# Text tokens gathered and normed in two halves, weights loaded early, image norm in half-steps beside the encoder

**Profiler page.** One profiled execution on the slowest core, in us unless ns is written; L12 is line 12 of the kernel. 1 busy time (PEld: TensorE's weight loads), 2 busy tenths in 40 slices (PEclk: granted clock), 3 DMA queues, 4 the chain that ended last, 5 costly groups with the idle time before them and its releaser, 6 DMA issues.

```text
span 737.6 us, 32558 instructions
## 1 busy us (share of the span) xinstructions
PE 599.0 (81%) x11870; PEld 517.2 (70%) x11870; DVE 501.9 (68%) x3749; ACT 315.6 (43%) x1954; POOL 78.7 (11%) x251
## 2 busy tenths in 40 slices
PE   6996879999999999999997566776776777677763
PEld 5765669999999999999986455555565555555542
DVE  5774777778777777777776556665665666566664
ACT  2675445555555555555554233333333333333330
POOL 7755000000000000000000010011011011101101
PEclk9998555555555555555555555555555555555555
DMA  8990000000000000000000000000000000000000
GB/s 320 398 371 1 3 3 4 2 0 0 0 0 0 0 0 0 0 0 0 0 2 3 2 1 1 0 0 0 0 0 0 0 0 0 0 0 0 1 1 22
DMA packets 5458, 20.97 MB, mean 28 GB/s; under 512 B 2593, under 2 KB 2595, under 8 KB 3238
## 3 DMA queue, kind: packets, MB, share of 16 engines
q1 hardware_dynamic: 3846, 19.64, 7.0%
q0 software_dynamic: 768, 0.53, 0.2%
q10 hardware_dynamic: 800, 0.20, 0.1%
HBM read 19.98 MB, written 0.39 MB: 28 GB/s over the span
## 4 chain that ended last, share of the span: by engine, by line
issue 85%; PE 6%; POOL 5%; DVE 2%; DMA 1%; POOLq 1%; ACT 1%; SPq 0%; DVEq 0%
POOL rt L452 2%; PE p_b L464 1%; PE p_a L464 1%; PE zA L464 1%; POOL ru L452 1%; PE p_x L464 1%; DMA X<-xg 1%; POOL rstd L452 1%; PE zB L464 1%; DVE qsum L953 1%; POOLq L451 1%; PE p_x L512 0%; DVE beats L1262 0%; PE p_small L464 0%; ACT qk L791 0%
## 5 line engine op out<-in xcount | busy, mean ns | idle before, releaser
L901 ACT ACTIVATE p_x<-G 128x8 f32<-128x8 f32 x576 | 103.8, 180 | 218.7 <-DVE G L1139 218.7
L1152 DVE TENSOR_TENSOR ha<-osc,p_x 128x8 f16<-128x8 f32 x576 | 93.7, 163 | 94.0 <-ACT p_x L901 93.9
L1133 DVE SCALAR_TENSOR_TENSOR prod<-G 128x16 f32<-128x16 f32 x576 | 101.1, 176 | 80.3 <-ACT G L896 77.8
L464 PE MATMUL zA<-ha,Ua 128*128 128x8 f16 x1152 | 113.2, 174 | 50.1 <-DVE ha L1152 45.7
L464 PEld LDWEIGHTS zA<-ha,Ua 128*128 128x128 f16 x1152 | 81.0, 104 | 83.2 <-DVE ha L1152 73.8
L896 ACT ACTIVATE G<-zA 128x24 f32<-128x24 f32 x384 | 73.2, 191 | 128.8 <-PE zA L464 127.2
L464 PE MATMUL zA<-ha,Ul 128*128 128x8 f16 x1152 | 105.6, 168 | 0.0
L1139 DVE SCALAR_TENSOR_TENSOR G<-prod 128x8 f32<-128x8 f32 x576 | 95.9, 166 | 6.6
L1145 DVE TENSOR_SCALAR osc<-G 128x8 f32<-128x8 f32 x576 | 94.8, 165 | 0.0
L464 PE MATMUL zA<-hb,Ua 128*128 128x8 f16 x1152 | 92.6, 174 | 0.6 <-DVE hb L1158 0.2
L464 PEld LDWEIGHTS zA<-ha,Ul 128*128 128x128 f16 x1152 | 85.4, 108 | 0.0
(11 more groups left out here) (255 smaller groups left out, 1818.9 us busy)
## 6 DMA issues: line engine op xcount, KB each, us to landing
X<-xg SPq DMA_DIRECT2D x8, 1024.0 KB
XT<-xt SPq DMA_DIRECT2D x8, 1024.0 KB, 12.4
ca<-packa SPq DMA_DIRECT2D x1, 1024.0 KB, 17.2
ca<-packa SPq DMA_DIRECT2D x1, 978.5 KB, 16.3
ca<-packa SPq DMA_DIRECT2D x1, 264.5 KB, 2.9
emb<-table,hidx POOLq DMA_INDIRECT x16
out<-fin SPq DMA_DIRECT2D x2, 96.0 KB, 1.9
out<-fin ACTq DMA_DIRECT2D x2, 96.0 KB, 1.9
```

Of the source, the lines that this page charges most:

```text
L464: return pe.matmul(o, l, r, start=start, stop=stop, skip_group_check=True)
L901: act.activation(tc[d], G[d][:, 1 - par, 0, :], ACT.Tanh, scale=0.5).then_inc(L["tanhc"][d], 1)
L1133: v.scalar_tensor_tensor(prod[d][:, :, :], G[d][:, par, 2:4, :], 1.0, G[d][:, par, 0:2, :], ALU.add, ALU.mult).then_inc(L["prod"][d], 1)
L1152: v.tensor_tensor(ha[d][:, :], osc[d][:, :], tc[d], ALU.mult).then_inc(L["ha"][d], 1)
```

**Old kernel.**

- time, median of 3 runs: 739.43 us (739.21 to 739.71)
- profiled execution: time / span: 739.52 us / 737.6 us
- mean granted TensorE clock: 0.546
- busy: PE / DVE / ACT / POOL: 599.0 / 501.9 / 315.6 / 78.7 us
- hardware transfers q1: 19.64 MB

**Reference program.**

```python
def tokens_of_image(x, Wq, bq, Wk, bk, Wv, bv, Wo, bo):      # x: 8, 64, 64, 64; 8x8 windows, 8 heads
    q = x.reshape(b, d, gw, GS, gh, GS).mean(axis=(3, 5))
    ...
    scores = jnp.einsum('bhqd,bhkd->bhqk', qp, kp) / jnp.sqrt(jnp.float32(dh))
    attn = jax.nn.softmax(scores, axis=-1)
    ctx = jnp.einsum('bhqk,bhkd->bhqd', attn, vp)
    ...
    return q + ctx @ Wo.T + bo                                  # 8, 64 tokens, 64

def tokens_of_text(x, shared_embedding, hash_weights_table):  # x: 8, 128 integers
    hw = hash_weights_table[x]
    hashes = (a * x[..., None] + b) % P % M + IC
    ...
    embs = shared_embedding[hashes]
    return jnp.einsum('bsh,bshe->bse', hw, embs)              # 8, 128 tokens, 64

h = concatenate([tokens_of_image, tokens_of_text], axis=1)    # 8, 192 tokens, 64
h = h + attn(layernorm(h))     # a forward and a backward LSTM (hidden 128) over the 192 tokens;
                               # their last states are the input of a decoder LSTM of 192 steps; @ Wo + bo
h = h + ffn(layernorm(h))      # the upper half of the tokens by a router weight through a GELU MLP
```

**Change tried.** The first small memsets of GpSimd move behind the late half of the text, so that the hash begins earlier. The gathers go from the last chunk to the first, with a semaphore for each half, and the text is weighted, summed and centred in two halves. Its variances, roots (Newton's steps) and scaling go from GpSimd to VectorE, inside the strip loop. The encoder's and the decoder's weights are loaded between the pixels of the first strips and split into high and low parts in the first rounds of the loop, and no longer beside the first encoder chunk. The norm of the last two image chunks is done one chunk at a time in half-step slots, with its Newton steps on GpSimd. The splitting of the normed text into high and low parts moves from GpSimd to ScalarE and VectorE, behind the transposes. `keep_clock` stays as it is.

```diff
+        LATE = range(EARLY, IMG_CHUNKS)
+        def decoder_weights(part):
+            return ((A("Ud"), Ua[:, 1024:1536], Ul[:, 1024:1536], 1),
+                    (ca[:, PA["Wd0"][0]:PA["Wd1"][1]], Wda[:, :], Wdl[:, :], 2))[part]
...
             pixels(1)
+            sp.dma_start(ca[:, PA_STRIP:PA_ENC], packa[:, PA_STRIP:PA_ENC]).then_inc(s_ce, 16)
             sp.dma_start(cc[:, :], packc).then_inc(s_cc, 16)
             pixel_rows(0)
+            pixels(2)
+            sp.dma_start(ca[:, PA_ENC:PA_DEC], packa[:, PA_ENC:PA_DEC]).then_inc(s_cd, 16)
             sp.dma_start(cb[:, :], packb).then_inc(s_cb, 16)
-            for n in range(2, STRIPS):
+            pixel_rows(1)
+            for n in range(3, STRIPS):
                 pixels(n)
                 pixel_rows(n - 1)
-                if n == STRIPS - 1:
-                    sp.dma_start(ca[:, PA_STRIP:PA_ENC], packa[:, PA_STRIP:PA_ENC]).then_inc(s_ce, 16)
             pixel_rows(STRIPS - 1)
-            sp.dma_start(ca[:, PA_ENC:PA_N], packa[:, PA_ENC:PA_N]).then_inc(s_cd, 16)
+            sp.dma_start(ca[:, PA_DEC:PA_N], packa[:, PA_DEC:PA_N]).then_inc(s_cl, 16)
...
-            for d in range(2):
-                pool.memset(G[d][:, :, 0:4, :], 0.0).then_inc(L["gates"][d], 1)
...
-            for k in range(TXT_CHUNKS):
+            for k in reversed(range(TXT_CHUNKS)):
+                landed = S["gath_late"] if k >= TXT_CHUNKS // 2 else S["gath_early"]
                 for h in range(2):
                     pool.indirect_dma_start(
                         out=emb[:, h, k, :], out_offset=None, in_=table,
                         in_offset=bass.IndirectOffsetOnAxis(ap=hidx[:, h * B + k:h * B + k + 1], axis=0)
-                    ).then_inc(S["gath"], 16)
+                    ).then_inc(landed, 16)
                 pool.indirect_dma_start(
                     out=hwt[:, k, :], out_offset=None, in_=hashw,
                     in_offset=bass.IndirectOffsetOnAxis(ap=widx[:, k:k + 1], axis=0)
-                ).then_inc(S["gath"], 16)
-            pool.wait_ge(S["gath"], 3 * TXT_CHUNKS * 16)
-            for h in range(2):
-                pool.tensor_tensor(emb[:, h, :, :], emb[:, h, :, :],
-                                   hwt[:, :, h:h + 1].broadcast_to([128, TXT_CHUNKS, D]), ALU.mult).then_inc(S["txt"], 1)
-            pool.wait_ge(S["txt"], 2)
-            pool.tensor_tensor(txt[:, :, :], emb[:, 0, :, :], emb[:, 1, :, :], ALU.add).then_inc(S["txt"], 1)
...
+                ).then_inc(landed, 16)
+            half = TXT_CHUNKS // 2
+            def text_centred(n, j):
+                c = slice(j * half, j * half + half)
+                def each(ap):
+                    return ap[:, c].rearrange("p (b o) -> p b o", o=1).broadcast_to([128, half, D])
+                for h in range(2):
+                    pool.tensor_tensor(emb[:, h, c, :], emb[:, h, c, :],
+                                       hwt[:, c, h:h + 1].broadcast_to([128, half, D]), ALU.mult).then_inc(S["tmul"], 1)
+                pool.wait_ge(S["tmul"], 2 * n + 2)
+                pool.tensor_tensor(txt[:, c, :], emb[:, 0, c, :], emb[:, 1, c, :], ALU.add).then_inc(S["txt"], 1)
+                pool.wait_ge(S["tsum"], n + 1)
+                pool.tensor_scalar(tmean[:, c], tmean[:, c], 1.0 / D, None, ALU.mult).then_inc(S["tmean"], 1)
+                pool.wait_ge(S["tmean"], n + 1)
+                pool.tensor_tensor(txtn[:, c, :], txt[:, c, :], each(tmean), ALU.subtract).then_inc(S["tcen"], 1)
+                pool.wait_ge(S["tcen"], n + 1)
+                pool.tensor_tensor(txt_sq[:, c, :], txtn[:, c, :], txtn[:, c, :], ALU.mult).then_inc(S["tsq"], 1)
+            pool.wait_ge(S["gath_late"], 3 * half * 16)
+            text_centred(0, 1)
+            for d in range(2):
+                pool.memset(G[d][:, :, 0:4, :], 0.0).then_inc(L["gates"][d], 1)
+                pool.memset(G[d][:, :, 4, :], 0.0).then_inc(L["ogate"][d], 1)
+                pool.memset(ha[d][:, :], 0.0).then_inc(L["ha"][d], 1)
+                pool.memset(hb[d][:, :], 0.0).then_inc(L["hb"][d], 1)
+            pool.memset(three_half[:, :], 1.5).then_inc(S["memset"], 1)
+            pool.memset(i_three[:, :], 1.5).then_inc(S["memset"], 1)
+            pool.memset(ones16[:, :], 1.0).then_inc(S["memset"], 1)
+            pool.memset(xn[:, :], 1.0).then_inc(S["memset"], 1)
+            pool.memset(XC[:, :], X_SCALE).then_inc(S["memset"], 1)
+            pool.wait_ge(S["gath_early"], 3 * half * 16)
+            text_centred(1, 0)
+            pool.wait_ge(s_cl, 16)
...
+            late = rcol[:, EARLY:IMG_CHUNKS]
+            pool.wait_ge(S["memset"], 6)
+            pool.wait_ge(S["iseed"], 3)
+            for r in range(3):
+                for m, (o, a, b, op) in enumerate(((irt[:, :], late, late, ALU.mult),
+                                                   (iru[:, :], irt[:, :], vhalf[:, EARLY:IMG_CHUNKS], ALU.mult),
+                                                   (irt[:, :], iru[:, :], i_three[:, :], ALU.add),
+                                                   (late, irt[:, :], late, ALU.mult))):
+                    pool.tensor_tensor(o, a, b, op).then_inc(S["inewton"], 1)
+                    pool.wait_ge(S["inewton"], 4 * r + m + 1)
...
-            def text_raw():
-                pe.wait_ge(S["txt"], 3)
-                pe.wait_ge(S["qm"], STRIPS)
-                pe.wait_ge(S["qk"], STRIPS)
...
+            def text_raw(n, j):
+                pe.wait_ge(S["txt"], n + 1)
+                if n == 0:
+                    pe.wait_ge(S["qk"], STRIPS)
+                else:
+                    pe.wait_ge(S["qm"], STRIPS)
+                for k in range(4 * j, 4 * j + 4):
+                    last = pe.transpose(tt_bank[j][0:D, (k % 4) * 128:(k % 4) * 128 + 128], txt[:, k, :], A("ident"))
                 last.then_inc(S["tt_mm"], 1)
-            def text_normal():
-                pe.wait_ge(S["txtn"], 4)
-                pe.wait_ge(S["exp"], STRIPS)
-                pe.wait_ge(S["pt"], STRIPS)
-                for j in (1, 0):
-                    for k in range(4 * j, 4 * j + 4):
-                        last = pe.transpose(tn_bank[j][:, (k % 4) * 128:(k % 4) * 128 + 128],
-                                            txt2[:, k, :, :].rearrange("p i d -> p (i d)"), A("ident"))
-                    last.then_inc(S["tn_mm"], 1)
+            def text_normal(n, j):
+                pe.wait_ge(S["txtn"], n + 1)
+                pe.wait_ge(S["exp"] if j == 1 else S["pt"], STRIPS)
+                for k in range(4 * j, 4 * j + 4):
+                    last = pe.transpose(tn_bank[j][:, (k % 4) * 128:(k % 4) * 128 + 128],
+                                        txt2[:, k, :, :].rearrange("p i d -> p (i d)"), A("ident"))
+                last.then_inc(S["tn_mm"], 1)
...
+                if i == 5:
+                    pe.wait_ge(S["sq"], 1)
+                    variances(0, EARLY, p_cen[:, 256:258])
...
                 elif i == 5:
-                    pe.wait_ge(S["sq"], 1)
-                    variances(0, EARLY, p_cen[:, 256:258])
-                    text_raw()
+                    text_raw(0, 1)
                 elif i == 6:
-                    pe.wait_ge(S["tnewton"], NEWTON)
+                    text_raw(1, 0)
+                    pe.wait_ge(S["tnewton"], TEXT_NEWTON)
                     spread_roots(0, EARLY, troot[:, TXT_CHUNKS:TXT_CHUNKS + EARLY], p_cen[:, 256:512])
-                    text_normal()
-            def last_chunk(u):
-                if u == 3:
-                    pe.wait_ge(S["h1"], STRIPS)
-                    centre(EARLY, IMG_CHUNKS, p_b)
-                elif u == 5:
-                    pe.wait_ge(S["sq"], 2)
-                    variances(EARLY, IMG_CHUNKS, p_t)
-                elif u == 13:
-                    pe.wait_ge(S["root"], ROOTS)
-                    spread_roots(EARLY, IMG_CHUNKS, rcol[:, EARLY:IMG_CHUNKS], p_t)
+                    text_normal(0, 1)
+            text_normal(1, 0)
+            def beside(hs):
+                for c in LATE:
+                    if hs == 4 + 2 * (c - EARLY):
+                        pe.wait_ge(S["h1"], STRIPS)
+                        centre(c, c + 1, p_b)
+                    elif hs == 12 + 2 * (c - EARLY):
+                        pe.wait_ge(S["sq"], 1 + IMG_CHUNKS - EARLY)
+                        variances(c, c + 1, p_t)
+                    elif hs == 22 + 2 * (c - EARLY):
+                        pe.wait_ge(S["inewton"], 12)
+                        spread_roots(c, c + 1, rcol[:, c:c + 1], p_t)
...
+                act.activation(txt_cols(XK, slice(0, 128), j), tn_bank[j][:, :], ACT.Copy, scale=X_SCALE).then_inc(S["xk_txt"], 1)
...
+                if i == -2:
+                    act.wait_ge(s_ce, 16)
+                    scaled(WK[:, :], A("Wx2"), 2, W_SCALE, S["wk"])
...
+                    roots(1, 0, EARLY, p_cen[:, 256:512])
+                    text_high(1)
...
+                elif i == -2:
```

(220 more changed lines are left out.)

58 lines of the change are left out of this document (removed).

**Effect.** About level: a run takes 0.22% more time than it did.

The kernel after takes 741.88 us (median of 20 executions, 739.36 to 743.08); the kernel before, beside it, takes 739.60 us (738.95 to 741.46). The ratio is 1.0022, with a 95% interval of 1.0014 to 1.0030: slower, by 1.6 us as the ratio has it and by 2.3 us between the medians. Before, the profiled execution was at its median.

A forecast was written before the change was run, and what follows sets the result against it. The prediction took saturated transfers in the strip loop and, at the front's end, TensorE's wait for GpSimd's text norm to set the time. Start, front, cooling and first encoder chunk: 739.4 + 0 + 1 - 4.5 = 735.9 us, range 729 to 741.

The forecast's parts named there:

- the front as long as before or 1 us longer: Strip loop and text norm: the wait removed and the strips' lateness cancel, so the front changes by 0 or 1 us worse.
- The strips late by 6 to 6.5 us, and 1 us more if TensorE cools: Strip loop: early weights and decoder splits delay strips after strip 3 by 6 to 6.5 us; cooling adds 1 us.
- forecast 4.4 us late: Strip loop: early weights, 1.8 MB at 406 GB/s ahead of strip 3's pixels, take about 4.4 us.
- the forecast 2: Strip loop: VectorE's low parts of the decoder weights, between strip 3's group sum and the maxima, take about 2 us.
- The moved text norm worth 6.5 us: End of the front: text norm moved ahead onto VectorE removes TensorE's wait for GpSimd, about 6.5 us.
- The first encoder chunk 4.5 us shorter: First encoder chunk: of 6.5 us lost to decoder weights and Newton steps, most leaves; gain 4.5 us.
- what leaves: First encoder chunk: most of eight lost half-steps of 0.81 us, 6.5 us put down to decoder weights and Newton steps.
- the work that stays: First encoder chunk: centring, spreading and normalising remain and cost about 2 us.
- The rest of the encoder at half clock, limited as now: Encoder after its first chunk: stays at the clock of 0.50, with no change in what limits it.
- The prediction's rival: Front: late pixels and several strips at half clock lose 7 us, kernel 742 us; a slower result was given 0.18.

**Why the prediction was wrong.**

The prediction said 735.9 us, 729 to 741: the front as long as before or 1 us longer, and 4.5 us gained in the first encoder chunk. Measured were 741.9 us, 2.3 us above before by the medians and 1.6 us by the ratio. Two steps failed. The front did not end where it ended: it ended 5.3 us later (first encoder tanh at 82.01 against 76.67 us). And the first encoder chunk gained 1.2 us, not 4.5.

The main cause of the slowdown is the order of the transfers. Two weight transfers of 1024 KB and 768 KB now stand before the pixels of strip 3. With those two put back behind the pixels, and the splits kept in their rounds, the kernel took 736.8 us against 741.9: 5.1 us by the medians and 4.2 us by the ratios to before (0.9965 against 1.0022), more than the whole loss either way. As every split of weights still ran in that kernel, on other data, it is not the work of splitting. With the transfers in front and the decoder's weights not split the pixels were nearly as late (group sum of strip 3 at 28.34 us, behind a wait of 4.04 us), and the kernel took 743.2 us. In the run with the old order the clock did not fall in the strip loop (granted clock 1.00 at 32 to 40 us, against 0.57 after the change).

Point by point, in the profiled executions:

- The strips late by 6 to 6.5 us, and 1 us more if TensorE cools: the mechanism was right, with both of its parts, and the total too small: the tokens of strip 4 came 8.9 us late (60.32 against 51.45 us). The pixels of strip 3 were forecast 4.4 us late, and VectorE's group sum of them started 5.9 us later (29.27 against 23.39 us). With the two transfers put back it started at 24.95 us, so they account for 4.3 us, as forecast, and 1.6 us have a cause that was not traced. The trace is also the latest of six with this order of transfers; in the other five the group sum started at 27.93 to 28.55 us. From this group sum to the tokens of strip 4 it took 28.1 us before and 31.1 us after. It took 29.2 us in two runs with the splits and a full clock at 32 to 40 us, the one with the old order and the one with the text's roots moved behind the strip's work. So the splits cost some 1.2 us of the forecast 2, and the low clock 1.8 us, where 1 us had been allowed for.
- The moved text norm worth 6.5 us: too large. From strip 4's tokens to the first encoder tanh the kernel took 25.2 us before (51.45 to 76.67) and 21.7 us after (60.32 to 82.01): 3.5 us gained. VectorE's wait of 6.89 us at the front's end is gone. But the new work stands on VectorE ahead of the maxima and copies that TensorE waits for: 2.15 us in round 5 of the strip loop, behind the roots, and 1.92 us in round 7, behind the scaling and splitting of the text. The prediction priced what left GpSimd and left out what arrived on VectorE. Nor is the wait for GpSimd all gone: VectorE waits 1.66 us for its last squares of the text. Before them GpSimd had stood 7.45 us for the means that VectorE computes in round 3, and then did the memsets that were moved there (2.0 us, 56.99 to 58.98 us). What these two cost was not tested. The waits of the kernel after, from the waits view of 14 to 80 us:

```profile
DVE qsum L957 <- DMA X<-xg: 4.1, 2, 3.3
PE zB L460 <- DVE ysb L989: 4.1, 2, 2.2
```

- The first encoder chunk 4.5 us shorter: this step missed by most: 33.3 us became 32.0. GpSimd's twelve Newton steps now end after TensorE wants the roots, and TensorE waits 1.53 us for them; without that wait the chunk took 30.3 us (and the kernel 740.65 us, not clear of the noise). The rows of the cell tanh show most of the rest. Undisturbed they are 0.81 us apart, so 32 half-steps take some 26 us, and 7.3 us were lost before and 6.0 us after. At the chunk's end two tanhs stand 2.03 us apart in both kernels (107.92 to 109.95 us before, 112.02 to 114.05 us after). These 1.2 us beyond a half-step the prediction had counted with what leaves. Of the 6.0 us, 1.7 are the wait, 1.2 this, and the other 3.1 the work that stays, centring, spreading and normalising, forecast at 2 us. Doing the centring in two groups makes it longer: 0.79 us of TensorE each, against 1.22 us for both together before. Which of that work holds the half-steps was not tested.
- The rest of the encoder at half clock, limited as now: so it was, 0.50 in both traces.

In the traces the sum of the parts is 8.87 - 3.53 - 1.24 = 4.10 us, and the decoder's first input came 4.0 us later (405.7 against 401.7 us). The medians differ by less, 2.3 us, as the profiled execution was one of the long ones.

The prediction's rival, "the front loses 7 us and the kernel takes 742 us" if the pixels come late and TensorE runs several strips at half clock, came to the measured time partly by luck. Its direction was right, but the clock was low for 6 to 7 us, about one strip, and the front lost 5.3 us; the gain of 4.5 us in the encoder that its sum also holds did not come, and the two errors offset each other.

The times after the change lie in two groups: five of 20 at 739.4 to 739.7 us, and fifteen at 741.4 to 743.1. The mean granted clock is 0.549 in each of the five and 0.546 to 0.548 in the fifteen, so the shorter executions had more full clock. In which stretch they had it is not shown, as only one of them all was profiled, a long one.

**What to carry to other kernels.**

While the transfer engines are saturated, a weight loaded early is not free: it delays whatever is queued behind it, so list the first consumer of each transfer and keep that order. When a chain moves to another engine, price it twice, as what it stops delaying and as what now stands behind it in the new queue. Idle matmuls that hold the clock over a gap take TensorE's time themselves: here 20 of them held strip 0's tokens back by 1.3 us, most of what the full clock then gave. And one trace of a kernel is one execution: take a shift from several before a cause is hung on its last microsecond.

**What the runs showed of the hardware.**

In the trace of the changed kernel VectorE waited 3.28 us for pixels, and TensorE, which waits for VectorE, was busy 0.00 us from 30 to 31 us, 0.33 us from 31 to 32 and, after a burst, 0.18 us from 34 to 35. The granted clock read 0.50, 1.2 GHz, from 33 to 39 us and 1.00 again from 40 us; the matmuls behind the late pixels ran at half speed too. The page "TensorE: Matmul & The Clock Gate" of the Trainium skill, in its section "HAM oscillation — how this bites in real kernels", describes this: a wait for a transfer lets the clock fall, and the next block starts cold. The trace of the changed kernel agrees.

The same wait did not always bring it. Two of the experiments have the same code up to 40 us, the one with the text's roots moved (first row, VectorE's wait 2.88 us) and the one without the wait for GpSimd's Newton steps (second row, 3.45 us). Their clocks over 32 to 40 us differ from each other and from the 0.57 above:

```profile
32.00:40.00 8.00, 6.29 (x110) 4.45 (x99) 7.24 (x14) 4.92 (x21) 6.30 (x6) 1.00 1.02 399
32.00:40.00 8.00, 6.50 (x77) 4.46 (x77) 6.06 (x12) 4.01 (x16) 5.87 (x8) 0.79 1.02 395
```

So the clock behind one gap varies from execution to execution of the same code. With 20 idle matmuls in the gap it read 1.00 there in both runs that had them, but one run without them read 1.00 as well.

The busy share of the transfer engines did not tell how much they moved: at 16 to 24 us it read 1.01 before, at 406 GB/s, and 1.03 after, at 367 GB/s.
